# The pseudo-inverse loop's side work for the next batch: attn1 scores one step earlier, exponentials in four pieces

**Profiler page.** How to read it: one execution, slowest core, us unless ns; L and a number is a source line. 1 busy time by engine, 2 the same in 40 slices (tenths; PEclk the granted TensorE clock), 3 DMA queues, 4 the chain that set the end, 5 groups by cost and what they waited for, 6 DMA issues and landing times. The chain is left out here.

```text
span 737.3 us, 15131 instructions
## 1 busy us (share of the span) xinstructions
PE 678.3 (92%) x6016; PEld 524.8 (71%) x6016; DVE 413.6 (56%) x839; ACT 374.1 (51%) x1022; POOL 237.0 (32%) x211
## 2 busy tenths in 40 slices
PE   8789798999999999999979999969999999989896
PEld 5587687989898989888866555547666666647555
DVE  3305738676758576675635333336777777764422
ACT  4515745574746555656236555425555555544531
POOL 6433433445435343445530211123222222201001
PEclk9658679999999999999998999967999999996999
DMA  8100000000000000000000000000000000000000
GB/s 319 60 0 2 1 2 1 1 2 2 2 1 2 2 1 2 2 1 2 2 1 1 1 1 1 1 0 2 1 1 1 1 1 1 1 1 1 1 15 17
DMA packets 4990, 8.49 MB, mean 12 GB/s; under 512 B 3576, under 2 KB 4088, under 8 KB 4536
## 3 DMA queue, kind: packets, MB, share of 16 engines
q1 hardware_dynamic: 4328, 7.46, 2.8%
q10 hardware_dynamic: 592, 0.07, 0.1%
HBM read 6.97 MB, written 0.55 MB: 10 GB/s over the span
## 5 line engine op out<-in xcount | busy, mean ns | idle before, releaser
L956 POOL TENSOR_TENSOR STD<-STD,NN 91x492 f32<-91x492 f32 (+1 forms) x96 | 104.0, 1101 | 142.0 <-ACT STD L875 74.0
L676 PE MATMUL PS<-ST 128*91 128x123 f32 x768 | 92.7, 271 | 6.0 <-DVE ST L1091 5.9
L1085 DVE SCALAR_TENSOR_TENSOR NN<-ST,PS 91x492 f32<-91x492 f32 x96 | 63.0, 662 | 54.5 <-PE PS L676 54.5
L676 PEld LDWEIGHTS PS<-ST 128*91 128x91 f32 x768 | 83.5, 159 | 12.3 <-DVE ST L1091 8.5
L676 PE MATMUL PS<-NN 128*91 128x123 f32 (+1 forms) x768 | 88.7, 266 | 3.2 <-DVE NN L1085 3.2
L676 PEld LDWEIGHTS PS<-NN 128*91 128x91 f32 x768 | 81.3, 159 | 10.2 <-DVE NN L1085 6.4
L875 ACT ACTIVATE STD<-ST 91x492 f32<-91x492 f32 (+1 forms) x96 | 51.7, 569 | 40.9 <-DVE ST L1091 40.9
L1707 PE MATMUL PS<-QR,KA 128*128 128x270 f32 x256 | 72.0, 412 | 0.0
L1821 DVE TENSOR_SCALAR CL<-PS,K 128x270 f32<-128x270 f32 x144 | 65.7, 496 | 9.7 <-PE PS L1707 4.3
L1091 DVE SCALAR_TENSOR_TENSOR ST<-PS,STD 91x492 f32<-91x492 f32 (+1 forms) x96 | 55.9, 599 | 21.1 <-POOL STD L956 12.1
L1762 ACT ACTIVATE EX<-CL,NG 128x540 f32<-128x540 f32 x64 | 46.7, 741 | 32.8 <-DVE CL L1821 32.7
(11 more groups left out here) (324 smaller groups left out, 1260.9 us busy)
## 6 DMA issues: line engine op xcount, KB each, us to landing
MB<-mat SPq DMA_DIRECT2D x1, 2048.0 KB, 8.7
TP<-taps SPq DMA_DIRECT2D x1, 1204.0 KB, 15.5
MA<-mat SPq DMA_DIRECT2D x1, 1120.0 KB, 10.7
WI<-wide SPq DMA_DIRECT2D x1, 902.0 KB, 12.5
CO<-const SPq DMA_DIRECT2D x1, 512.0 KB, 13.3
out<-OS SPq DMA_DIRECT2D x8, 45.0 KB
XA<-xpatch SPq DMA_DIRECT2D x1, 256.0 KB, 2.9
CO<-const SPq DMA_DIRECT2D x1, 192.0 KB
```

The costliest lines, as they stand in the source:

```text
L676: last = nc.tensor.matmul(PS[0:NL, PINV + q, h % 4 * SW + c0:(h % 4 + 1) * SW], x[:, h, 0:NL], x[:, h, c0:SW], start=True, stop=True)
L956: nc.gpsimd.tensor_tensor(TD[:, 4 * q:4 * q + 4, c0:SW], SA[:, 4 * q:4 * q + 4, c0:SW], NN[0:NL, 4 * q:4 * q + 4, c0:SW], ALU.subtract).th ...
L1085: v.scalar_tensor_tensor(out=NN[0:NL, own, :], in0=ST[0:NL, b % 2, own, :], scalar=N_S, in1=heads4(PS[0:NL, PINV + q, 0:4 * SW]), op0=ALU. ...
```

**Old kernel.**

- median time of 3 runs: 742.24 us
- profiled execution: 739.4 us, its span 737.3 us
- TensorE matmuls busy: 678.3 us, 92% of the span
- VectorE busy: 413.6 us, 56%
- ScalarE busy: 374.1 us, 51%
- GpSimd busy: 237.0 us, 32%
- exponentials of attn1 (line 821): 128, 40.4 us
- TD subtractions on GpSimd (line 956): 96, 104.0 us
- pseudo-inverse steps with the side work for a next batch: about 110 to 345 us of the span

**Computes.**

```python
def _pinv(a, iters=6):
    ...
    for _ in range(iters):
        az = a @ z
        z = 0.25 * z @ (13.0 * I - az @ (15.0 * I - az @ (7.0 * I - az)))
    return z
...
attn1 = softmax(einsum('bhid,bhjd->bhij', q, k_l))
attn2 = softmax(einsum('bhid,bhjd->bhij', q_l, k_l))
attn3 = softmax(einsum('bhid,bhjd->bhij', q_l, k))
out = (attn1 @ _pinv(attn2)) @ (attn3 @ v)
res = conv_general_dilated(v, res_kernel, ...)     # 33 taps along the sequence
out = (out + res) @ w_out + b_out
```

**Modification.** The attn1 scores for the next batch are issued after step 4 on TensorE, not after step 5. Their two maxima are no longer taken together after step 5, but one after step 4 (behind the sums of attn3) and one after step 5, and the reciprocal of the attn3 sums moves from step 5 to step 6. The 16 exponentials, before in two pieces of eight after the SA copies of steps 6 and 7, are in four pieces of four: the first at step 5 and so ahead of the SA copies of steps 6 and 7, the other three behind those. The two transposes of attn3 wait for two and for four pieces. The residual of the batch before moves from step 8 to step 7.

```diff
--- before.py
+++ after.py
@@ -614,7 +614,7 @@
                     last.then_inc(sem("f_s1"), 1)
 
                 def turn3(b, t):
-                    pe.wait_ge(sem("f_e1"), upto(b, 2, t + 1))
+                    pe.wait_ge(sem("f_e1"), upto(b, 4, 2 * t + 2))
                     for h in range(H):
                         last = nc.tensor.transpose(PS[0:UT, bank(b, 2 * t + h // 4), h % 4 * NL:(h % 4 + 1) * NL],
                                                    E3[:, h, t * UT:(t + 1) * UT], ident[0:NL, 0:NL])
@@ -708,7 +708,7 @@
                                                 OC[:, hh, :], start=True, stop=True)
                     last.then_inc(sem("f_out"), 1)
 
-                FRONT = {0: project, 1: values, 2: scores3, 5: scores1, 7: lambda b: turn3(b, 0), 8: lambda b: turn3(b, 1),
+                FRONT = {0: project, 1: values, 2: scores3, 4: scores1, 7: lambda b: turn3(b, 0), 8: lambda b: turn3(b, 1),
                          9: weigh, 10: turn_weighed}
                 BACK = {3: lambda b: attend(b, 0), 4: lambda b: attend(b, 1), 6: out_proj}
 
@@ -814,13 +814,12 @@
                         if b:
                             act.wait_ge(sem("f_p1"), upto(b - 1, 1, 1))
                             act.wait_ge(sem("f_z1"), upto(b - 1, 2, 2))
-                    for r in (2 * k, 2 * k + 1):
-                        for hh in range(2):
-                            for t in range(2):
-                                h, c = 4 * hh + r, (2 * hh + t) * NL
-                                last = nc.scalar.activation(E1_[:, h, t, :], PS[0:UT, bank(b, r), c:c + NL], ACT.Exp,
-                                                            bias=M1[:, hh, r, t:t + 1],
-                                                            accum_out=Z1[:, 0, 2 * h + t:2 * h + t + 1])
+                    for hh in range(2):
+                        for t in range(2):
+                            h, c = 4 * hh + k, (2 * hh + t) * NL
+                            last = nc.scalar.activation(E1_[:, h, t, :], PS[0:UT, bank(b, k), c:c + NL], ACT.Exp,
+                                                        bias=M1[:, hh, k, t:t + 1],
+                                                        accum_out=Z1[:, 0, 2 * h + t:2 * h + t + 1])
                     last.then_inc(sem("f_e1"), 1)
 
                 def turned3(b):
@@ -847,7 +846,8 @@
                     nc.scalar.copy(WX[:, :, :], PS[:, bank(b, 0), 0:2 * NL].rearrange("p (k n) -> p k n", k=2)
                                    ).then_inc(sem("f_wx"), 1)
 
-                FRONT = {0: query, 2: exps3, 6: lambda b: exps1(b, 0), 7: lambda b: exps1(b, 1), 8: turned3, 9: weighed}
+                FRONT = {0: query, 2: exps3, 5: lambda b: exps1(b, 0), 6: lambda b: (exps1(b, 1), exps1(b, 2)), 7: lambda b: exps1(b, 3),
+                         8: turned3, 9: weighed}
 
                 def opened(b):
                     if b > 1:
@@ -912,8 +912,7 @@
                     nc.scalar.activation(EE[:, i % 2, :, :].rearrange("p (k r) n -> p k r n", k=2)[:, :, 2:4, :],
                                          DD[:, :, :, :], ACT.Exp).then_inc(sem("n_exp"), 1)
 
-                both1 = lambda b: (exps1(b, 0), exps1(b, 1))
-                ALONG = {0: query, 4: exps3, 6: both1, 7: turned3}
+                ALONG = {0: query, 4: exps3, 6: lambda b: [exps1(b, k) for k in range(4)], 7: turned3}
                 warm(ACT.Exp)
                 copied(0, 0)
                 copied(0, 1)
@@ -1013,10 +1012,10 @@
                     return [quad(b, UT, 4 * NL).rearrange("p r (k t n) -> p k r t n", k=2, t=2)[:, hh, :, :, :]
                             for hh in range(2)]
 
-                def top1(b):
-                    dve.wait_ge(sem("f_s1"), upto(b, 1, 1))
-                    for hh, s1 in enumerate(halves1(b)):
-                        v.tensor_reduce(M1[:, hh, :, :], s1, AX.X, ALU.max, negate=True).then_inc(sem("f_m1x"), 1)
+                def top1(b, hh):
+                    if hh == 0:
+                        dve.wait_ge(sem("f_s1"), upto(b, 1, 1))
+                    v.tensor_reduce(M1[:, hh, :, :], halves1(b)[hh], AX.X, ALU.max, negate=True).then_inc(sem("f_m1x"), 1)
 
                 def total3(b):
 
@@ -1039,7 +1038,7 @@
                 def total1(b):
 
                     e1 = E1_[:, :, :, :].rearrange("p h t n -> p (h t) n")
-                    dve.wait_ge(sem("f_e1"), upto(b, 2, 2))
+                    dve.wait_ge(sem("f_e1"), upto(b, 4, 4))
                     v.scalar_tensor_tensor(out=Z1[:, 1, :], in0=e1[:, :, 0], scalar=float(ZL - 1), in1=Z1[:, 0, :],
                                            op0=ALU.mult, op1=ALU.add).then_inc(sem("f_z1"), 1)
 
@@ -1071,8 +1070,8 @@
                     v.tensor_tensor(mine[:, 0:N], PS[D:128, TAIL, 0:N], mine[:, 0:N], ALU.add
                                     ).then_inc(sem("f_res"), 1)
 
-                FRONT = {0: (key,), 1: (value,), 2: (top3,), 4: (total3,), 5: (top1, inverse3), 8: (total1, inverse1),
-                         10: (small,)}
+                FRONT = {0: (key,), 1: (value,), 2: (top3,), 4: (total3, lambda b: top1(b, 0)),
+                         5: (lambda b: top1(b, 1),), 6: (inverse3,), 8: (total1, inverse1), 10: (small,)}
 
                 def body(b):
                     for it in range(ITERS):
@@ -1093,7 +1092,7 @@
                                                            scalar=S_M, in1=TD[:, own, c0:SW],
                                                            op0=ALU.mult, op1=ALU.add).then_inc(sem("f_st"), 1)
                             k = 2 * it + n
-                            if b and k == 8:
+                            if b and k == 7:
                                 residual(b - 1)
                             if b + 1 < B:
                                 for work in FRONT.get(k, ()):
@@ -1131,7 +1130,7 @@
                     v.tensor_scalar(ZR[:, i % 2, :], z[:, 2, :], CO[0:NL, C_DV:C_DV + 1], None, ALU.mult
                                     ).then_inc(sem("n_zr"), 1)
 
-                ALONG = {0: (key,), 1: (value,), 3: (top3,), 5: (top1,), 6: (total3,)}
+                ALONG = {0: (key,), 1: (value,), 3: (top3,), 5: (lambda b: top1(b, 0), lambda b: top1(b, 1)), 6: (total3,)}
                 shifted(0)
                 for i in range(B):
                     if i + 1 < B:
```

**Predicted.** TensorE was taken to bound the pseudo-inverse loop. Per batch, 1.1 us transpose wait plus 0.4 us new gap, less 0.33 and 0.4 us of old gaps, gave 0.8 us, 5.4 us in seven: 747.5 us, 8 in 10 between 740.5 and 752.

**After the run.** Run time went up by 1.5%.

The changed kernel took 752.76 us (median of 4 runs, 748.28 to 755.49); the kernel before, beside it, 741.54 us (4 runs, 739.73 to 743.15). The ratio is 1.0146, with a 95% interval of 1.008 to 1.0212: slower. In a second series on one chip, with more runs, the changed kernel took 749.2 us (10 runs, 745.81 to 756.08) and the kernel before 747.09 us (25 runs, 739.23 to 750.33); the ratio there is 1.0061, interval 1.002 to 1.0102. The kernel is slower both times, by different amounts, and the reason for that is part of the result.

The account below looks back on a forecast made before the run.

Parts of the forecast that it names:

- main cause: ScalarE: SA copies, 1.19 us, wait for the first exponential piece and stand before the second; first transposes 1.0 to 1.2 us later.
- The direction: Whole kernel: chance 0.58 for slower by over 0.5%, 0.27 for within 0.5%, 0.15 for faster by over 0.5%.
- the late TD: Step 8: SA copies slip from 163.70 by the same 1.0 to 1.2 us, and TD and the attn3 copies with them.
- The start of the exponentials: ScalarE: exponentials still wait for both maxima, whose end stays where it was, 158.71, so they start no earlier.
- The sum inside the loop: Pseudo-inverse loop: 1.1 + 0.4 - 0.33 - 0.4 = 0.8 us lost in a batch, 5.4 us in seven.
- The wait of the transposes: TensorE, first attn3 transposes: they begin about 1.0 to 1.2 us later and TensorE stands still; 1.1 us in the sum.
- The gap before step 6: TensorE: no side work after step 5 and ST delayed about 0.9 us by the maximum; a new gap of about 0.4 us.
- The 0.33 us before step 7: TensorE: the old gap before step 7 goes, a gain of 0.33 us in a batch.
- the gap before step 10: TensorE: absorbed in the slip, as the residual is out of step 8; a gain of 0.40 us in a batch.

**Why the prediction was right in the main cause and wrong in the time.**

The prediction said 747.5 us, between 740.5 and 752; measured were 752.76 us against 741.54 us, and 749.2 us against 747.09 us in a longer second series. The direction was right.

**The main cause** of the slowdown was named correctly: the first piece of the exponentials stands on ScalarE ahead of the SA copies (the scaled copies of ST from which GpSimd makes TD, which VectorE needs for the next ST), waits there for the second maximum, and pushes the copies between the first and the second piece. The attn3 transposes on TensorE need two pieces and wait 0.68 us, GpSimd's subtractions start late, and step 8 starts 3.29 us after step 7 in place of 2.40 us. With only the exponentials cut and moved, the pseudo-inverse loop took 275.3 us against 267.9 us before; with the whole change but the exponentials kept behind the copies, it took 266.0 us. With everything it took 274.0 us. The prediction let the late TD act on step 8 only. It also holds back the ST of step 7: VectorE ended its first half 2.86 us after step 7, so that step 8 would have started late, by an estimated 0.46 us or more (2.86 - 2.40), even without the transposes' wait.

**The start of the exponentials.** The prediction said that they would not start earlier, since the second maximum stays behind VectorE's work of step 5. Nearly so: they start 1.38 us after step 6 in place of 1.91 us, but step 6 itself comes 0.36 us later, so 0.17 us are gained.

**The sum inside the loop** was 0.8 us a batch, 5.4 us in seven. Measured were 35.05 - 34.30 = 0.75 us a batch in the middle of the loop, 1.03 us in the first batch and 5.44 us in the seven, so the agreement with 5.4 us is in part luck: the terms were further off than the sum. The loop as a whole lost 6.1 us. The rest is mainly 0.57 us in the eighth batch, for which the prediction had no term: the residual, moved from step 8 to step 7, stands there ahead of the NN that step 9 needs. The wait of the transposes, put at 1.1 us, cost 0.89 us from step to step, of which 0.68 us shows as idleness and the rest is mostly overlap with step 7 that was lost. The gap before step 6, put at 0.4 us, is 0.30 us, and 0.36 us in distance. The 0.33 us before step 7 went as said, with 0.40 us in distance.

**The step that failed in the sum** is that the gap before step 10 would be absorbed (-0.4 us): it is 0.36 to 0.48 us in the changed kernel, against 0.40 and 0.70 us by turns before (second to seventh batch), so about 0.1 us went. The size itself was read from one batch, where every second one had 0.70 us. I had taken the residual's 1.0 us out of step 8 as if VectorE's time were a sum of its rows. Two small operations there, on the sums of attn1, end when GpSimd's subtractions end. With the residual alone moved, a batch took 34.31 us against 34.30 us. By the Trainium skill, "SBUF — State Buffer", section "Who interferes with whom", a VectorE instruction with two SBUF inputs contends with GpSimd instructions that read SBUF, and so does one in a two-port mode; the one that comes second stands still until the other is over. The trace agrees for the first of the two operations, which has two SBUF inputs: on 16 elements in a partition it took 0.91 us and ended with GpSimd's first subtraction. The second has one input; it took 1.01 us and ended with GpSimd's second subtraction, and no trace here shows in which mode it ran.

**The step that failed in the time** is that the measured difference was taken to be the loop's alone. Of the 16.0 us between the two profiled spans, 7.1 us lie behind the loop in unchanged code, at a mean granted clock of 0.92 against 0.94, and 2.8 us ahead of it. The kernel before, run more often, reached 739.23 us at 0.932 and 748.21 us at 0.921, a spread of 9 us that owes nothing to any edit. The page of before had shown slices below full clock behind the loop, and the range had no term for them. The change itself is worth between 6 us (the loops) and 8 us (executions at the same mean clock of 0.932), about 1%; so 3 to 5 us of the 11.2 us of the first comparison are clock by this estimate, and they put the median of 752.76 us above the upper end of the range, 752 us.

By the Trainium skill, "TensorE: Matmul & The Clock Gate", section "What's actually happening", the clock gate has two states, half and full, set by how busy TensorE has been of late. The traces agree on the levels: the granted clock of the changed kernel was 1.00 in the loop and 0.50 between 500 and 520 us. Why one program has more of the lower level in one execution than in the next, its mean clock going from 0.919 to 0.932, no run here shows.

**What to carry to other kernels.**

Before work is put ahead of a copy on an in-order engine, ask what that work waits for: here one group of exponentials waited for a maximum, and held back a copy that before had cost nothing, as it was made during that very wait. When work is cut into pieces, look at what comes between the pieces that one consumer needs: here the cutting itself cost nothing that shows, and the copies between the first and the second piece did. Work moved for the batches in the middle can cost something in the last one, which has less to overlap it: here 0.57 us. When a change is worth about 1%, cut both traces at the same instructions and compare the stretch that was edited, and look at the granted clock before the difference of medians is put down to the edit.

**What the runs showed of the hardware that was not expected.**

- A VectorE operation on 71x16 elements took from 0.114 to 0.993 us in one kernel; the long ones seen in the timelines ended with GpSimd's subtraction. The trace counts this as busy time of VectorE, with no idle time and no releaser.
- The same program on the same chip took 739.23 us at a mean granted clock of 0.932 and 748.21 us at 0.921. In the loop the granted clock was 1.00 (2.4 GHz) in all six profiled executions; the lower level, 1.2 GHz, came in stretches ahead of the loop and behind it.
- The loop, at full clock, repeats to 0.1 us (274.0 and 273.9 us), while the whole time of the same kernel spread over 10 us.
